# Attention maxima: one ScalarE copy and a replicating transfer, with the second score pass a step later

## The edit

ScalarE copies the transposed maxima once (32 x 128) into a new buffer `nm_rows`, waits for that copy to end, and issues a transfer that writes the eight copies into `q_stack`. `p2` waits for that transfer, by two semaphores in turn, and stands one step later; so does all that follows it, on every engine, and the loops are one step longer. The transpose of the maxima also waits for the copy before it. In the late steps TensorE does the second half of `p2` straight after that transpose and the first half of `pv` between the last two `p1`; ScalarE's copy of `u` stands ahead of the first exponential in all steps; `LATE` is one block earlier.

```diff
--- before.py
+++ after.py
@@ -228,12 +228,13 @@
         gathered = [self.sem(f"a{l}_gathered{r}") for r in range(YG)]
 
         cleared = [self.sem(f"a{l}_cleared{r}") for r in range(SLOTS)]
+        spread = [self.sem(f"a{l}_spread{r}") for r in range(2)]
 
         C_AT, V_AT, K_AT, Q_AT, X_AT = (-4, -1, -2, 0, -2) if rope else (-4, -1, -2, 4, 2)
         STAT_AT, NORM_AT = (-9, -4) if rope else (-6, -1)
         HIGH_AT = (2, 2) if rope else (1, 1)
         MID_AT = (3, 3) if rope else (2, 2)
-        LATE = 20 if rope else 24
+        LATE = 19 if rope else 23
         GATHER = 20
         FIRST = -17
 
@@ -251,6 +252,7 @@
             rstd = sb("rstd", [P, 2, GB])
             negmax = sb("negmax", [P, 2, 2, BLK])
             nm_cols = sb("nm_cols", [P, 2, P], BF16)
+            nm_rows = sb("nm_rows", [P, 2, P], BF16)
             nm_parts = nm_cols[:, :, STACK_ROWS:P].rearrange("p r (a n b) -> p r a n b", a=2, n=2)
             v_st = sb("v_st", [P, 2, 2 * V_HALF])
             v_par = v_st[:].rearrange("p r (n x) -> p r n x", n=2)[:, :, :, 0:BLK * V_COLS]
@@ -409,11 +411,11 @@
                         nc.gpsimd.tensor_tensor(nm_parts[:, r, :, 1], negmax[:, r], nm_parts[:, r, :, 0],
                                                 ALU.subtract).then_inc(s["split"], 1)
 
-                    for t in range(FIRST, B + 2):
+                    for t in range(FIRST, B + 3):
                         if 0 <= t - 1 < B:
                             split(t - 1)
-                        if 0 <= t - 2 < B:
-                            values(t - 2)
+                        if 0 <= t - 3 < B:
+                            values(t - 3)
                         for w, offset in ((1, K_AT), (0, Q_AT)):
                             g = at(t, offset + 1)
                             if rope and g is not None:
@@ -485,11 +487,15 @@
 
                     def copy_nm(b):
                         act.wait_ge(s["nm_tr"], b + 1)
+                        wait(act, spread[b % 2], 16 * (b // 2))
+                        nc.scalar.activation(nm_rows[STACK_ROWS:P, b % 2], nm_psum[STACK_ROWS:P], ACT.Copy,
+                                             ).then_inc(s["nm_out"], 1)
                         wait(act, s["p2"], 2 * (b - SLOTS * GB) + 2)
                         rows = q_stack[STACK_ROWS:P, b // GB % SLOTS].rearrange(
                             "p (b j t) -> p b j t", b=BLK, j=GB)[:, :, b % GB]
-                        nc.scalar.activation(rows, nm_psum[STACK_ROWS:P].unsqueeze(1).to_broadcast(
-                            [MAX_ROWS, BLK, P]), ACT.Copy).then_inc(s["nm_out"], 1)
+                        act.wait_ge(s["nm_out"], b + 1)
+                        act.dma_start(rows, nm_rows[STACK_ROWS:P, b % 2].unsqueeze(1).to_broadcast([MAX_ROWS, BLK, P]),
+                                      ).then_inc(spread[b % 2], 16)
 
                     def copy_yT(b):
                         act.wait_ge(s["y_tr"], b + 1)
@@ -501,7 +507,7 @@
                         nc.scalar.activation(words, self.zero[0:STACK_ROWS].unsqueeze(1).to_broadcast(
                             [STACK_ROWS, 2, BLK * GT // 2]), ACT.Copy).then_inc(cleared[slot], 1)
 
-                    for t in range(FIRST, B + 3):
+                    for t in range(FIRST, B + 4):
                         for w, offset in ((1, K_AT), (0, Q_AT)):
                             g = at(t, offset + HIGH_AT[w])
                             if g is not None:
@@ -509,23 +515,20 @@
                             g = at(t, offset + MID_AT[w])
                             if g is not None:
                                 middle(w, g)
-                        late = t - 2 >= LATE
-                        if not late and 0 <= t - 3 < B:
-                            copy_u(t - 3)
-                        if 0 <= t - 2 < B:
-                            exp(0, t - 2)
-                        if late and 0 <= t - 3 < B:
-                            copy_u(t - 3)
+                        if 0 <= t - 4 < B:
+                            copy_u(t - 4)
+                        if 0 <= t - 3 < B:
+                            exp(0, t - 3)
                         if 0 <= t - 1 < B:
                             copy_nm(t - 1)
-                        if 0 <= t - 2 < B:
-                            exp(1, t - 2)
+                        if 0 <= t - 3 < B:
+                            exp(1, t - 3)
                         for piece, offset in ((copy_c, C_AT), (copy_v, V_AT), (copy_x, X_AT)):
                             g = at(t, offset)
                             if g is not None:
                                 piece(g)
-                        if 0 <= t - 3 < B:
-                            copy_yT(t - 3)
+                        if 0 <= t - 4 < B:
+                            copy_yT(t - 4)
                         n = NSLOT * GB // B
                         if l == 0 and t >= 0 and t % GB == 1 and t < B:
                             rows = self.xs[:].rearrange("(c p) d -> p c d", p=P)
@@ -630,7 +633,7 @@
 
                     if l == 1:
                         first_statistics, first_norm = self.ffn1_norms(dve, s["x_add"])
-                    for t in range(FIRST, B + 4):
+                    for t in range(FIRST, B + 5):
                         for j in range(GB):
                             g = at(t, STAT_AT + j)
                             if g is not None:
@@ -646,20 +649,20 @@
                             g = at(t, offset + 1)
                             if g is not None:
                                 (rotate_swapped if rope else remainder)(w, g)
-                        if 0 <= t - 4 < B:
-                            add_x(t - 4)
+                        if 0 <= t - 5 < B:
+                            add_x(t - 5)
                         if 0 <= t < B:
                             maxima(t, 0)
                             maxima(t, 1)
-                        if 0 <= t - 3 < B:
-                            normalise(t - 3)
+                        if 0 <= t - 4 < B:
+                            normalise(t - 4)
                         if 0 <= t < B:
                             maxima(t, 2)
                             maxima(t, 3)
                         if l == 0 and t >= EARLY_STATS:
                             u = t - EARLY_STATS
                             for unit in ((u,) if t < B else range(2 * u - 10, 2 * u - 8)):
-                                if 2 * unit + 1 <= min(t - 4, SCALES_AT[2] - 1):
+                                if 2 * unit + 1 <= min(t - 5, SCALES_AT[2] - 1):
                                     dve.wait_ge(s["x_add"], 2 * unit + 2)
                                     self.half_statistics(dve, unit)
                         if l == 1 and t == 0:
@@ -732,7 +735,7 @@
                         last.then_inc(s["p1"], 1)
 
                     def p2(b, half):
-                        pe.wait_ge(s["nm_out"], b + 1)
+                        pe.wait_ge(spread[b % 2], 16 * (b // 2 + 1))
                         if b < LATE or (b == LATE and half == 0):
                             wait(pe, s["exps"], 2 * b + half)
                         elif b == LATE:
@@ -752,8 +755,8 @@
                         if half == 0:
                             pe.wait_ge(s["v_st"], b + 3)
                             wait(pe, s["u_out"], b)
-                            if b + 1 < B:
-                                pe.wait_ge(s["nm_out"], b + 2)
+                            if b + 2 < B:
+                                pe.wait_ge(s["nm_out"], b + 3)
                         pe.wait_ge(s["exps"], 2 * b + half + 1)
                         for par in range(2):
                             for j in range(4):
@@ -765,7 +768,8 @@
 
                     def transpose_nm(b):
                         pe.wait_ge(s["split"], b + 1)
-                        wait(pe, s["u_out"], b - 1)
+                        wait(pe, s["u_out"], b - 2)
+                        wait(pe, s["nm_out"], b)
                         nc.tensor.transpose(nm_psum, nm_cols[:, b % 2], self.ident16[:]).then_inc(s["nm_tr"], 1)
 
                     def output(b):
@@ -802,18 +806,18 @@
                                     for back in range(1, GB):
                                         a_free(t - back)
                                     product(w, g, swapped)
-                        late = t - 2 > LATE
-                        if not late and 0 <= t - 3 < B:
-                            pv(t - 3, 1)
-                        if 0 <= t - 2 < B:
-                            if t == 2:
+                        late = t - 3 > LATE
+                        if not late and 0 <= t - 4 < B:
+                            pv(t - 4, 1)
+                        if 0 <= t - 3 < B:
+                            if t == 3:
                                 pe.wait_ge(s["zeroed"], 3)
                                 pe.wait_ge(s["head_cols"], 16 * (SLOTS - 1))
-                            p2(t - 2, 0)
```

(30 more changed lines are left out.)

## The computation

```python
def reference(x, ctx_1024, ...):
    # attention of layer 0 (with rope), layer 1 the same without rope
    q, k, v = q.reshape(B, T, H, D), ...        # H = 16, D = 8, per block of 128 tokens
    scores = jnp.einsum('bhqd,bhkd->bhqk', q, k) * scale
    attn = jax.nn.softmax(scores, axis=-1)
    y = jnp.einsum('bhqk,bhkd->bhqd', attn, v)
    ...
    x = x + _L0_xattn_ref(_layernorm(x), ctx_1024, ctx_1024, ...)
    x = x + _L0_ffn_ref(_layernorm(x), ...)
    x = x + _L1_xattn_ref(_layernorm(x), ctx_1024, ...)
    x = x + _L1_ffn_ref(_layernorm(x), ...)
```

## Baseline

| | |
|---|---|
| time, median of 3 runs | 726.93 us (721.37 to 730.4) |
| profiled execution, first to last instruction | 724.2 us |
| first attention's maxima copies | 47.5 us onwards |
| second attention's maxima copies | to 649.0 us |
| TensorE busy (matmul) | 655.8 us, 91% |
| VectorE busy | 497.5 us, 69% |
| ScalarE busy | 439.3 us, 61% |
| ScalarE, exponentials, 128 | 131.0 us, 1024 ns each |
| ScalarE, maxima copies, 64 | 65.0 us, 1016 ns each |
| GpSimd busy | 293.2 us, 40% |

### Its profile

How to read it: one execution, slowest core, us unless ns; L and a number is a source line. 1 busy time by engine, 2 the same in 40 slices (tenths; PEclk the granted TensorE clock), 3 DMA queues, 4 the chain that set the end, 5 groups by cost and what they waited for, 6 DMA issues and landing times. The chain is left out here.

```text
span 724.2 us, 19629 instructions
## 1 busy us (share of the span) xinstructions
PE 655.8 (91%) x6708; PEld 496.3 (69%) x6708; DVE 497.5 (69%) x1423; ACT 439.3 (61%) x756; POOL 293.2 (40%) x476
## 2 busy tenths in 40 slices
PE   5879999999978999999999997927899999997997
PEld 4646766766656777899999997714666766664553
DVE  6778888778862606566667776628799977765862
ACT  5348888888844343455555554516788888883443
POOL 5764545441131377771027600456674322212100
PEclk9989999999998999999999998968999999997999
DMA  7698775556107111332225412686454545300011
GB/s 216 98 130 132 156 131 113 108 102 101 38 16 239 58 56 63 119 116 81 75 77 137 108 57 83 131 121 126 99 100 103 92 79 81 54 2 1 30 43 44
DMA packets 73408, 67.26 MB, mean 93 GB/s; under 512 B 9041, under 2 KB 64226, under 8 KB 73058
## 3 DMA queue, kind: packets, MB, share of 16 engines
q1 hardware_dynamic: 58802, 52.37, 35.3%
q0 software_dynamic: 4096, 8.40, 4.6%
q10 hardware_dynamic: 10416, 5.25, 2.7%
HBM read 22.07 MB, written 16.65 MB: 53 GB/s over the span
## 5 line engine op out<-in xcount | busy, mean ns | idle before, releaser
L609 DVE TENSOR_REDUCE a_negmax<-psum 128x4 f32<-128x512 f32 x256 | 164.2, 684 | 6.9 <-PE psum L729 6.3
L476 ACT ACTIVATE temp<-psum 128x1024 f32<-128x1024 f32 x128 | 131.0, 1024 | 19.0 <-PE psum L747 12.8
L729 PE MATMUL psum<-a_k_stack,a_q_stack 96*128 96x256 bf16 x512 | 83.1, 280 | 8.0 <-DVE a_negmax L609 5.1
L761 PE MATMUL psum<-temp,a_v_st 128*18 128x128 f32 x2048 | 81.3, 276 | 4.3 <-ACT a_q_stack L491 1.1
L1389 PE MATMUL psum<-f_bxT,f_bw 128*128 128x128 f32 x624 | 82.6, 275 | 1.5 <-DVE f_bw L1240 1.5
L1403 PE MATMUL psum<-f_w,f_h 128*128 x624 | 82.3, 275 | 0.0
L407 POOL CAST a_nm_cols<-a_negmax 128x16 bf16<-128x16 f32 x64 | 13.6, 213 | 166.7 <-DVE a_negmax L609 166.5
L964 POOL DMA_INDIRECT xs<-scratch,slots x64 | 62.5, 976 | 44.5 <-DVE slots L1179 25.6
L747 PE MATMUL psum<-a_q_stack,a_k_stack 128*128 128x128 bf16 x1024 | 79.8, 222 | 0.5
L761 PEld LDWEIGHTS psum<-temp,a_v_st 128*18 128x18 f32 x2048 | 46.4, 97 | 45.8 <-issue 39.3
L1389 PEld LDWEIGHTS psum<-f_bxT,f_bw 128*128 128x128 f32 x624 | 75.8, 192 | 1.8 <-ACT f_bxT L1051 1.7
(11 more groups left out here) (195 smaller groups left out, 1204.4 us busy)
## 6 DMA issues: line engine op xcount, KB each, us to landing
a_k_stack<-a_k_parts SPq DMA_DIRECT2D x192, 64.0 KB
a_q_stack<-a_q_parts SPq DMA_DIRECT2D x96, 128.0 KB
xs<-zeros ACTq DMA_DIRECT2D x8, 640.0 KB, 5.1
f_w<-in_f_w SPq DMA_DIRECT2D x18, 256.0 KB, 5.1
scratch<-xs SPq DMA_DIRECT2D x18, 256.0 KB, 3.1
ys<-f_y_out SPq DMA_DIRECT2D x18, 256.0 KB
scratch<-in_ctx SPq DMA_DIRECT2D x16, 256.0 KB, 7.4
x<-in_x SPq DMA_DIRECT2D x8, 256.0 KB, 5.7
```

What stands on the lines that cost most here:

```text
L476: nc.scalar.activation(pt[:, unit].rearrange("p a b t -> p (a b t)"), ps[:, bank:bank + 2].rearrange("p a n -> p (a n)"), ACT.Exp, scale=S ...
L609: nc.vector.tensor_reduce(negmax[:, b % 2, :, 2 * unit:2 * unit + 2].rearrange("p n b -> p b n"), ps[:, P1_BANK + unit % 2].rearrange("p ( ...
L729: last = nc.tensor.matmul(ps[:, P1_BANK + unit % 2, 2 * j * P:2 * (j + 1) * P], q_cols(b, blk, STACK_ROWS), k_cols(b, blk, STACK_ROWS, sli ...
L761: last = nc.tensor.matmul(ps[32 * j:32 * j + V_COLS, PV_BANK, bass.ts(half, P)], v_st[:, b % 2, c0:c0 + V_COLS], pt[:, half, par, j], star ...
```

## Expected

The prediction took ScalarE and TensorE handing work to each other as the bound. From 727 us: +3 longer ScalarE steps, -5 earlier first values, +6 fill and drain, +2 transfer contention gave 733 us, range 717 to 752.

## On the chip

New time over old: 1.028, so slower.

The changed kernel takes 747.13 us (742.56 to 750.01) against 725.36 us for the kernel before on the same chip: a ratio of 1.028, 95% interval 1.024 to 1.032. It is slower by about 22 us. The profiled execution spans 743.8 us, against 724.2 before.

The account below looks back on a forecast made before the run.

Parts of the forecast that it names:

- within 2%: Whole kernel: the case that its time stays within 2% of the kernel before, given a chance of 0.58.
- ScalarE gains nothing: Second attention's steps: copy, wait, issue and restart take 1.15 us instead of 1.03; some 35 steps, +3 us.
- The strongest rival: ScalarE's issue overlaps running work, some 45 steps shed 0.45 us: 713 us; faster by over 2% had chance 0.12.
- TensorE's first values no longer wait for the long copy: TensorE's first value products start earlier, 0.2 us in perhaps 25 steps: -5 us.
- A step more to fill and drain: Each attention's loop, one step longer, costs two exponentials and a product group, about 3 us each: +6 us.
- Contention of the transfers: 64 maxima transfers beside the stack transfers, DMA engines 0.76 busy, mostly land within 6 us: +2 us.

## Looking back

### Why the prediction was wrong: landings of 11 to 19 us were counted as 6

The prediction was 733 us, 717 to 752, with "within 2%" as the likeliest case. The time was 747.1 us, 22 us above the kernel before where 6 to 8 had been forecast: the direction was right and the time inside the range, but the size was wrong by a factor of three. Point by point:

**ScalarE gains nothing: right, with a term too large.** The forecast took the copy at 0.25 us, the wait for its end at 0.2, the issue at 0.6 and the restart at 0.1, 1.15 us in place of 1.03. The trace after shows 0.27 us for the copy, 0.09 for the wait, 0.59 for the issue and 1.05 us from the copy to the next exponential; so the 3 us put down for some 35 longer steps come to under 1 us by these figures. The strongest rival, an issue hidden under running work (713 us), is out by that. A transfer of the same kind elsewhere in the trace of before gave the price. ScalarE's busy time fell from 439.3 to 390.9 us and bought ScalarE no time on the path.

**TensorE's first values no longer wait for the long copy, 5 us given back: about right in size, the way to it only in part.** With the same transfers but no landing waited for, the kernel took 725.1 us against 726.3 us for the kernel before on the same chip, although its two drains are 5.2 us longer (next point). So the short copy and the new order together give back some 5 to 10 us, an estimate from these figures and the interval of the ratio (0.993 to 1.001). In the late steps of the first attention, where the projections have ended, a step fell from 4.35 to 4.15 us. But the wait that was to go was hardly there: in the profile of before TensorE's values wait 1.1 us in all for the long copy. With the new schedule it would have been: with the long copy kept, that kernel took 734.1 us and TensorE waited 9.1 us for it in the first attention alone.

**A step more to fill and drain: right for the drain.** 6 us were counted. With no landing waited for, from the last maxima copy to the last residual sum, the drain grew by 2.8 us in the first attention (-5.0 to -2.2 against the kernel before) and by 2.4 us in the second (-0.5 to +1.9), 5.2 us together. The new schedule with the long copy, 8.5 us slower than the kernel before, holds this and the waits for the copy. The fill was not told apart from the scatter of the profiles.

**Contention of the transfers: this step failed, and it is the main cause.** The prediction said that the transfers have one and a half steps, 6 us, to land, that they would "mostly be in time", and put 2 us to it. Waiting for landings costs about 22 us: the changed kernel takes 747.1 us; with the same transfers, packets and issues, but with nothing that waits for a landing, it took 725.1 us, no more than the 725.4 to 726.3 us of the kernel before. (That run multiplies 96 rows and leaves the maxima out; columns and number of matmuls are the same. A kernel that also multiplies 96 rows but keeps all the waits, with a transfer of one copy in place of eight, took 743.7 us on the same chip.) The profiles show most of it directly: in the changed kernel TensorE waits eight times for a landing, 13.8 us in all, and at the last residual sum it is 13.8 us behind the kernel without these waits. Another 3.7 us lie behind the last attention (see what stays open), and the rest of the 22 us is how the two profiled executions stand to their medians. Two places count most. The first is the start: transfers issued at 48.3, 52.2 and 62.0 us landed after 11.1, 18.9 and 10.8 us, TensorE waited 5.0 and 3.9 us for them, and by block 4 the kernel was 10.0 us behind. The second is late in the second attention: a transfer that landed after 8.5 us cost a wait of 1.45 us at 638 us, and the kernel fell back by 2.5 us at that block. The start's loss is not made up in the steps that follow: at the last block of the first attention the kernel is still 8.4 us behind.

**Why they land late.** Between 48 and 72 us the DMA engines are 0.98 busy, three quarters of it with SyncE's queue, which carries the stack transfers. Without the k stack transfers of the later groups the same maxima transfers landed in 2.1 to 2.9 us. The transfer's own size hardly matters: with 32 packets in place of 256 the first three still landed after 9.8, 16.2 and 10.1 us and the kernel took 743.7 us. The zero rows ahead on the same queue matter somewhat: moved to later steps, they brought the second landing from 18.9 to 12.2 us but left the first and third at 11.0 and 11.5 us, and where they now were TensorE waited 3.7 us for a landing, for 749.0 us in all.
The Trainium skill, "DMA: Bandwidth & Descriptors", section "Queues, rings and completion order", says that a transfer from ScalarE's queue runs on the same 16 engines as SyncE's, each engine taking turns between its queues by packet, and that the write to the semaphore lands only after every earlier write of that engine, across its queues. The traces agree with that as far as they go: 32 packets took 9.8 to 16.2 us to land beside the stack transfers, and 256 packets took 2.1 to 2.9 us without most of them. How much of the 11 us is turn-taking and how much the ordered end no run separates.

**How it was misread.** The prediction took a DMA share of 0.76 as room enough; that was a mean over 60 to 100 us, and the transfers that cost most were issued before it, from 48 us on. The trace of before held the answer in two places: the DMA view from 47 to 72 us stood at 9 tenths in most slices, and ScalarE's own zero-row transfer, issued at 47.5 us, took 19.7 us to land. The median of such transfers, 5.1 us, is below the slack of 6 us; the maximum is three times as long. A wait added for every block must be priced by the landings in the worst stretch, because each miss there holds up all that stands behind it.

**What stays open.** From block 1 to block 4 of the second attention every kernel with the new schedule falls back against the kernel before, by 1.5 to 4.8 us, with and without a transfer or a wait for it; no run isolates that. The last part of the 19.6 us between the two profiles, 3.9 us behind the last attention, comes with a longer time at the low clock; whether the waits for landings bring it about is not shown (below).

### What to carry to other kernels

When work moves from a busy engine to a transfer, add up copy, wait, issue and restart before counting the engine's gain: here 0.27 us of work kept its engine for 1.05 us, no less than the 1.03 us it replaced. Then look up how long a transfer issued at that very time takes to land, in the fullest slices of the DMA row, and compare it with the slack; the mean share and the median landing hide the blocks that stall. Making the transfer smaller did not help where it stood beside others that filled the engines. Count the second wait as well, that of the buffer's reuse two blocks later: in the kernel where it was the only wait for a landing, it held ScalarE for 8.26 us at once.

### What the runs showed of the hardware that was not expected

The issue itself can be held up. ScalarE's usual issue takes 0.59 us, but the second one, at 52.19 us, behind the first transfer of zero rows, took 3.31 us, in which ScalarE did nothing. It came again in the two kernels that left out waits for landings but kept the same transfers (3.29 and 3.08 us). It was gone without the k stack transfers (0.72 us at most), with the zero rows moved to later steps (0.73 us) and with 32 packets in place of 256 (0.77 us): here it took all three, full engines, the zero rows ahead and many packets.

TensorE's clock behind the last attention stood at 0.5 (1.2 GHz) for a time that differs from profile to profile. These are windows of the changed kernel (the last columns are the granted clock, the DMA share and GB/s); the engine was busy for 3.04 of the 5 us in which the clock fell:

```profile
675.00:680.00 5.00, 3.04 (x17) 2.73 (x14) 2.38 (x14) 1.20 (x2) 1.20 (x2) 0.60 0.00 0
685.00:690.00 5.00, 5.00 (x17) 3.46 (x16) 3.10 (x11) 1.03 (x2) 0.00 (x0) 0.50 0.00 0
690.00:695.00 5.00, 5.00 (x14) 1.95 (x13) 1.40 (x9) 1.91 (x4) 1.20 (x2) 0.69 0.00 0
```

And these are of the kernel with the zero rows later, in which it came back about 5 us earlier, although its last attention had ended 2.4 us later:

```profile
685.00:690.00 5.00, 5.00 (x19) 2.20 (x18) 1.75 (x5) 3.14 (x4) 0.54 (x1) 0.78 0.00 0
690.00:695.00 5.00, 5.00 (x21) 2.25 (x20) 3.62 (x17) 2.44 (x4) 1.20 (x2) 1.00 0.00 0
```

By the granted clock of such windows (an estimate) the low clock lasted about 10 us in the profiles of before and of the kernel with the zero rows later, and 17 us in that of the changed kernel; 7 us more at half speed are about 3.5 us. From the last residual sum to the end five of the profiles, that of before among them, take 64.9 to 65.3 us and three, the changed kernel's among them, 68.7 to 68.8 us, with the same work there. All three with the longer end wait for landings, and so does one of the five with the shorter; with one profile of each kernel it stays open whether the waits or chance decide it. A difference of 3.9 us between two profiles is in any case not the price of the attention itself.
